# One table of slots for all engine programs, integer weights staged in three buffers, and K for two batches at once

**Trace summary.** How to read it: one execution, slowest core, us unless ns; L and a number is a source line. 1 busy time by engine, 2 the same in 40 slices (tenths; PEclk the granted TensorE clock), 3 DMA queues, 4 the chain that set the end, 5 groups by cost and what they waited for, 6 DMA issues and landing times.

```text
span 425.0 us, 9875 instructions
## 1 busy us (share of the span) xinstructions
PE 377.5 (89%) x3458; PEld 334.1 (79%) x3458; DVE 302.3 (71%) x746; ACT 262.6 (62%) x599; POOL 175.7 (41%) x304
## 2 busy tenths in 40 slices
PE   3574768889999999999999999999999989798865
PEld 3563636779898989898989898989898869696754
DVE  6754727677787878878888878787878767454752
ACT  3255464677676767676776777677767556565441
POOL 5635353253535352625353444444353432322421
PEclk9856857999999999999999999999999999899999
DMA  6979465581737362655546372717171700000000
GB/s 160 205 160 184 94 81 101 76 138 35 129 71 125 75 129 72 108 91 101 100 92 109 83 118 74 125 44 156 39 125 30 133 26 27 28 26 9 18 26 27
DMA packets 49413, 37.70 MB, mean 89 GB/s; under 512 B 21712, under 2 KB 48848, under 8 KB 49360
## 3 DMA queue, kind: packets, MB, share of 16 engines
q1 hardware_dynamic: 48032, 34.63, 43.2%
q10 hardware_dynamic: 1328, 2.36, 1.6%
HBM read 14.04 MB, written 4.19 MB: 43 GB/s over the span
## 4 chain that ended last, share of the span: by engine, by line
PE 75%; ACT 7%; DVE 6%; POOL 5%; issue 3%; DMA 2%; SPq 1%; ACTq 0%; DVEq 0%
PE ps_w L733 29%; PE ps_w L726 11%; PE ps_o L864 7%; PE ps_b L843 7%; PE ps_a L831 6%; PE ps_w L718 6%; PE ps_w L745 5%; PE ps_w L766 3%; ACT xn L440 2%; POOL rstd L345 1%; DVE hid L694 1%; ACT x L407 1%; ACT probs L458 1%; PE ps_w L752 1%; SPq L290 1%
## 5 line engine op out<-in xcount | busy, mean ns | idle before, releaser
L733 PE MATMUL ps_w<-xn2T,wg 128*128 128x256 f32 x384 | 99.2, 293 | 2.5 <-DVE hid L698 2.1
L352 POOL TENSOR_TENSOR hidT<-hid,hidT 128x256 fp32r<-128x256 f32 x80 | 58.3, 735 | 89.1 <-ACT hidT L448 89.0
L458 ACT ACTIVATE probs<-ps_b 120x512 f32<-120x512 f32 x128 | 75.4, 589 | 31.7 <-PE ps_b L843 29.8
L733 PE MATMUL ps_w<-xn2T,wu 128*128 128x256 f32 x384 | 94.1, 279 | 0.0
L624 DVE TENSOR_REDUCE negmax<-ps_a 128x4 f32<-128x480 f32 x128 | 82.2, 646 | 1.5 <-PE ps_a L831 1.5
L472 ACT ACTIVATE tanh_g<-ps_w 128x256 f32<-128x256 f32 x96 | 36.5, 380 | 64.6 <-PE ps_w L733 63.8
L733 PEld LDWEIGHTS ps_w<-xn2T,wg 128*128 128x128 f32 x384 | 72.1, 188 | 3.7 <-DVE hid L698 2.8
L733 PEld LDWEIGHTS ps_w<-xn2T,wu 128*128 128x128 f32 x384 | 72.3, 188 | 0.0
L694 DVE SCALAR_TENSOR_TENSOR hid<-tanh_g,ps_w 128x256 f32<-128x256 f32 x96 | 39.9, 416 | 31.6 <-ACT tanh_g L472 30.4
L733 PE MATMUL ps_w<-wd,hidT 128*128 128x256 f32 x384 | 57.7, 297 | 3.8 <-DVE hidT L654 2.5
L843 PE MATMUL ps_b<-qs,ks 98*120 98x256 bf16 x256 | 51.6, 283 | 7.6 <-DMA qs<-shiftT 3.8
(11 more groups left out here) (90 smaller groups left out, 634.3 us busy)
## 6 DMA issues: line engine op xcount, KB each, us to landing
qs<-q SPq DMA_DIRECT2D x96, 128.0 KB, 5.0
ks<-k SPq DMA_DIRECT2D x96, 60.0 KB, 2.4
x_tok<-x SPq DMA_DIRECT2D x16, 256.0 KB, 5.4
x_res<-x SPq DMA_DIRECT2D x16, 256.0 KB, 3.7
out<-y SPq DMA_DIRECT2D x16, 256.0 KB, 4.8
ctx_raw<-ctx SPq DMA_DIRECT2D x16, 120.0 KB, 5.4
y<-wgT ACTq DMA_DIRECT2D x1, 768.0 KB, 8.3
y<-wuT ACTq DMA_DIRECT2D x1, 768.0 KB, 4.6
```

The source lines that it names most:

```text
L352: nc.gpsimd.tensor_tensor(hidT[:, 1, f], hid[:, f % 2], hidT[:, 0, f].bitcast(F32), ALU.subtract).then_inc(hid_lo, 1)
L458: nc.scalar.activation(probs[0:NKV, e % PROBS], ps_b[0:NKV], ACT.Exp).then_inc(exp_done, 1)
L733: last = nc.tensor.matmul(dst, lhsT, rhs, start=(start and k == 0), stop=(stop and k == len(terms) - 1), skip_group_check=True)
```

**Timings so far.**

| what | before |
|---|---|
| median of three runs | 433.49 us |
| the profiled execution's own time | 427.05 us |
| its span | 425.0 us, mean granted clock 0.947 |
| TensorE (PE) busy | 377.5 us (89%) |
| VectorE (DVE) busy | 302.3 us (71%) |
| ScalarE (ACT) busy | 262.6 us (62%) |
| GpSimd (POOL) busy | 175.7 us (41%) |
| chain that ended last | PE 75%, ACT 7%, DVE 6%, POOL 5%, issue 3%, DMA 2% |

**Task.**

```python
x = x + xattn(layernorm(x), ctx, ctx, Wq, bq, Wk, bk, Wv, bv, Wo, bo, temperature)
x = x + ffn(layernorm(x), w_gate, w_up, w_down)
# xattn: softmax(Q K^T * 16**-0.5 / temperature) V, then @ Wo.T + bo
# ffn: wg, wu, wd = int32 weights / 127; (silu(x wg^T) * (x wu^T)) wd^T
```

**Patch.** All programs now walk one table of slots, 32 to a batch. `LAG` gives the slot of each operation relative to its batch, `EVERY` the distance between repetitions, `SHIFT` a correction for single batches, and `START` the slots of what happens once. The slots order the instructions within each engine; the waits between engines are semaphores as before. The three integer weights have a buffer each (`y`, `x1`, `x_res`), ScalarE converts each to fp32r in one pass, VectorE makes the residual straight from the integers, and GpSimd checks it by a sum of squares. K and its splitting run for two batches at once; its rows are still copied batch by batch. The constant rows of `ks` are set by VectorE instead of GpSimd, and the loads of the weights and of x_res are issued at other places.

```diff
-STEPS = 8
 JOBS = [
-    (0, "k", 0, 2, 0), (0, "gateup", 3, -3, 1), (0, "normT1", 0, 2, 2),
...
+    ("k", 0, -59, 3),
+    ("normT1", 0, -56, 1),
+    ("q", 0, -51, 1),
+    ("v", 0, -45, 0),
+    ("shift", 0, 9, 2),
+    ("attQ", 0, 56, 3),
+    ("attQ", 1, 56, 1),
+    ("attT", 0, 61, 3),
+    ("wo", 0, 69, 0),
+    ("normT2", 0, 84, 2),
+    ("gateup", 0, 87, 2),
...
+    ("down", 0, 113, 3),
+    ("down", 1, 118, 1),
 ]
+LAG = {
+    "load x": -103, "load ctx": -94, "stats1": -78, "rsqrt1": -75, "var1": -75, "ctx lo": -72, "ctx hi": -71,
+    "norm1": -61, "k hi": -59, "normT1 hi": -57, "k rest": -56, "normT1 lo": -55, "k rows": -52, "k mid": -46,
...
+}
+EVERY = {
+    "rsum": 1, "k rows": 4, "q rows": 1, "exp": 4, "A": 4, "B": 4, "max": 4, "pv": 16, "pv copy": 15,
...
+START = {
+    "load wv": -115, "load wo": -57, "load bv": -124, "load bo": -29, "weight q": -64, "weight o": -30,
+    "weight v": -42, "ones rows": -44, "load wg": -70, "load wu": -65, "load wd": -73, "int hi": (-42, -26, -24),
+    "int lo": (-36, -29, -20), "look": (-30, -26, 6), "tell": 31, "sum": 36, "told": 32, "read": 68,
+}
+SHIFT = {
+    "A": {3: -1, 15: -2},
...
+def when(kind, ahead, every, parts):
+
+    steps = {}
+    for n in range(BATCHES):
+        for k in range(parts):
+            steps.setdefault(TURN * n + ahead + k * every + SHIFT.get(kind, {}).get(n, 0), []).append((n, k))
+    return steps
...
 # ScalarE
-                at_least(act, gint_lo, k)
-                nc.scalar.activation(raw_f, raw_i, ACT.Copy).then_inc(gint_f, 1)
-                act.wait_ge(gint_f, k + 1)
-                nc.scalar.activation(w[:, 0].rearrange("p c n -> p (c n)"), raw_f, ACT.Copy).then_inc(gint_hi, 1)
...
+                nc.scalar.activation(w[:, 0].rearrange("p c n -> p (c n)"), raw_int[k], ACT.Copy).then_inc(gint_hi, 1)
...
 # GpSimd
-            def integer_weight_lo(k, w):
...
+            def look_for_wide(k):
+
+                pool.wait_ge(gint_lo, k + 1)
...
+                    nc.gpsimd.tensor_tensor(wide_one, piece, piece, ALU.mult).then_inc(wide_got, 1)
+                    pool.wait_ge(wide_got, done + 1)
+                    nc.gpsimd.tensor_tensor(wide_sq, wide_sq, wide_one, ALU.add).then_inc(wide_got, 1)
...
 # VectorE
-            def look_for_wide(w, k):
...
+            def integer_weight_lo(k, w):
+
+                dve.wait_ge(gint_hi, k + 1)
+                flat = w[:, 1].rearrange("p c n -> p (c n)")
+                nc.vector.tensor_tensor(flat, raw_int[k], w[:, 0].bitcast(F32).rearrange("p c n -> p (c n)"),
+                                        ALU.subtract).then_inc(gint_lo, 1)
...
 # TensorE
-                    pe.wait_ge(ctx_lo, count(n, 1, 1))
+                    pe.wait_ge(ctx_lo, n // 2 + 1)
                     for m in range(CC):
-                        last = product(ps[:, m * NKV:(m + 1) * NKV],
-                                       [(wk[:, a, c, m * P:(m + 1) * P], ctxT[:, b, c]) for a, b in PARTS for c in range(CC)])
+                        last = product(ps[:, m * 2 * NKV:(m + 1) * 2 * NKV],
+                                       [(wk[:, a, c, m * P:(m + 1) * P], ctxT[:, b, c].rearrange("p b k -> p (b k)")) for a, b in PARTS for c in range(CC)])
```

More of the change, by code:

```diff
@@ L3 @@
 from contextlib import ExitStack
+from functools import lru_cache
 F32 = mybir.dt.float32
@@ L14 @@
 RING = 3
-FIRST, LAST = -3, 18
+BATCHES = 16
+TURN = 32
+GROUPS = 8
 JOBS = [
-    (0, "k", 0, 2, 0), (0, "gateup", 3, -3, 1), (0, "normT1", 0, 2, 2),
[L21 to L27, removed]
-]
@@ L29 @@
-STEPS = 8
+    ("k", 0, -59, 3),
[9 more added lines that the diff above has]
+    ("gateup", 0, 87, 2),
+    ("gateup", 1, 89, 0),
+    ("gateup", 2, 93, 1),
+    ("gateup", 3, 97, 2),
+    ("gateup", 4, 104, 3),
+    ("gateup", 5, 106, 0),
+    ("down", 0, 113, 3),
+    ("down", 1, 118, 1),
+]
+LAG = {
[3 rows of a table added]
+    "A": -22, "max": -19, "load x_res": -11, "shift rows": -1, "bias x_res": 4, "shift hi": 10, "shift lo": 13,
+    "exp": 21, "B": 21, "pv": 34, "pv copy": 37, "rsum": 57, "att": 58, "attT hi": 62,
+    "attT lo": 64, "x1": 72, "stats2": 73, "rsqrt2": 74, "var2": 74, "norm2": 82, "normT2 hi": 83,
+    "normT2 lo": 85, "tanh": 88, "gate": 89, "hid": 90, "hid hi": 92, "hid lo": 94, "hid lo last": 111,
+    "y": 117, "store": 157,
+}
@@ new lines @@
+EVERY = {
+    "rsum": 1, "k rows": 4, "q rows": 1, "exp": 4, "A": 4, "B": 4, "max": 4, "pv": 16, "pv copy": 15,
+    "tanh": 4, "gate": 4, "hid": 4, "hid hi": 4, "hid lo": 2, "y": 4,
+}
[3 more added lines that the diff above has]
+    "int lo": (-36, -29, -20), "look": (-30, -26, 6), "tell": 31, "sum": 36, "told": 32, "read": 68,
+}
@@ new lines @@
+SHIFT = {
+    "A": {3: -1, 15: -2},
+    "B": {1: -1},
+    "att": {1: -3},
+    "attQ": {0: 3, 1: -2},
+    "attT": {0: 3},
+    "attT hi": {0: 2},
+    "ctx hi": {0: -2},
+    "ctx lo": {0: -10, 2: -9},
+    "exp": {1: -2},
+    "hid lo": {14: 3},
+    "k rest": {2: 1},
+    "k rows": {2: 1},
+    "max": {15: -1},
+    "norm1": {3: -5},
+    "normT1": {3: -4},
+    "normT1 hi": {3: -4},
+    "normT2": {14: -2},
+    "pv": {0: 2},
+    "pv copy": {1: -1},
+    "q mid": {1: 7},
+    "q rest": {0: 5},
+    "q rows": {2: -3},
+    "q third": {15: -17},
+    "rsqrt2": {15: -3},
+    "rsum": {1: -4},
+    "shift lo": {0: -1, 1: -2},
+    "stats1": {2: -6},
+    "stats2": {0: 1},
+    "wo": {14: -3},
+    "x1": {1: 1},
+}
@@ new lines, with due, jobs_at @@
+FIRST, LAST = -142, TURN * (BATCHES - 1) + 204
+@lru_cache(None)
+def when(kind, ahead, every, parts):
[4 more added lines that the diff above has]
+    return steps
+def due(kind, step, parts=1):
+    return when(kind, LAG[kind], EVERY.get(kind, 0), parts).get(step, [])
+def jobs_at(step):
+    return [(kind, idx, n, bank) for kind, idx, ahead, bank in JOBS for n, _ in when(kind, ahead, 0, 1).get(step, []) if kind != "k" or n % 2 == 0]
@@ L71, in build @@
     PROBS = 6
-    AG = H * QT // STEPS
+    AG = H * QT // GROUPS
     Q_PARTS = (0, 1, 0, 2, 0, 1)
@@ L78, in build @@
     assert CC == 2 and QT == 2 and H * 16 == C and FC == 6 and NB == 16
-    assert H == HG * STEPS and AG * NKV <= 512
+    assert H == HG * GROUPS and AG * NKV <= 512 and NB == BATCHES
     es = ExitStack()
@@ L168, in build @@
         xres_in = [sem(f"xres_in{r}") for r in range(RING)]
-        ctx_in = [sem(f"ctx_in{r}") for r in range(RING)]
+        ctx_in = [sem(f"ctx_in{r}") for r in range(2)]
         qs_in = [sem(f"qs_in{r}") for r in range(RING)]
@@ L208, in job_count @@
         def job_count(kind, idx, n):
[L210 to L224, removed]
+            return n // 2 + 1 if kind == "k" else count(n, per_batch.get(kind, 1), idx + 1)
+        before, holder = {}, {}
+        for step in range(FIRST, LAST + 1):
+            for kind, idx, n, bank in jobs_at(step):
+                before[kind, idx, n] = holder.get(bank)
+                holder[bank] = kind, idx, n
         def bank_of(kind, idx):
-            return next(ps_w[bank] for _, k, x_, _, bank in JOBS if (k, x_) == (kind, idx))
-        def hidden_chunk(i, g):
-            return (i - 2, g - 5) if g >= 5 else (i - 3, g + 3) if g <= 2 else (None, 0)
+            return next(ps_w[bank] for k, x_, _, bank in JOBS if (k, x_) == (kind, idx))
         def wait_hidden_lo(eng, n, f):
@@ L274, in _ @@
             load_weight("q", wqT)
[L275 to L298, removed]
-                    for part in range(2):
[L300 to L310, removed]
+            def stack(kind, n, part, t, dst, arrived, parts):
+                at_least(sp, b_full, count(n - RING, GROUPS, GROUPS))
+                sp.wait_ge((hi, mid, lowest)[part][kind], job_count(kind, 0, n))
+                src = t[:, part, :, n % 2] if kind == "k" else t[:, part]
+                for r in range(len(parts)):
+                    if parts[r] == part:
+                        sp.dma_start(dst[n % RING][r * D:(r + 1) * D], src).then_inc(arrived[n % RING], 16)
@@ new lines, in step @@
+            def step(i):
+                if i == START["load wv"]:
+                    load_weight("v", wvT)
+                if i == START["load wo"]:
+                    load_weight("o", woT)
+                if i == START["load bv"]:
+                    sp.dma_start(bv_row[:], row(bv).to_broadcast([P, C])).then_inc(bv_in, 16)
+                if i == START["load bo"]:
+                    sp.dma_start(bo_row[:], row(bo).to_broadcast([P, C])).then_inc(bo_in, 16)
+                for n, _ in due("load ctx", i):
+                    if n > 0 and n % 2 == 0:
+                        load_ctx(n)
+                for n, _ in due("load x", i):
+                    if n > 0:
+                        load_x(n)
+                for n, _ in due("shift rows", i):
+                    sp.wait_ge(emptied["shift"], count(n, 1, 1))
+                    for part in range(2):
```

(204 more changed lines are left out.)

329 lines of the change are left out of this document (96 added, 233 removed), and 1 row of the table LAG.

**Outcome.** New time over old: 0.9723, so faster.

The changed kernel takes 417.76 us, the median of four runs (416.34 to 418.71), beside 431.31 us for the kernel before (426.45 to 436.25). The ratio is 0.9723, with a 95% interval from 0.9665 to 0.9781. The medians differ by 13.55 us; the ratio is taken from fast runs alone and the medians are not, so it stands for a gain nearer to 12 us. The profiled execution took 416.34 us, its span is 414.2 us, at a mean granted clock of 0.974.

What follows compares the result with a forecast made beforehand. The prediction took TensorE to bound the kernel. From 433.5 us it took 7.5 (period), 10 (fill) and 4 (drain) to get 412 us; it predicted 411 us, between 396 and 424.

Steps and rivals of the forecast that it cites:

- The period: Steady part, one batch after another: K for two batches in 240-column matmuls saves 0.54 us per batch, 7.5 us in all.
- The fill: Start, before TensorE is full: converting three weights in separate buffers, check off the path, saves 11 us, less 1 us: 10.
- puts the check off the path: In the fill: the check of the weights' residuals no longer stands in series on the chain that ended last.
- 1 us set aside: In the fill: taken back for GpSimd's about twenty check passes instead of three and K coming later for two batches.
- The drain: End of the kernel, while the pipeline empties: a gain of 4 us.
- finer slots for the last batches: The reason given for the gain of 4 us at the end of the kernel.
- The other side: New order leaves TensorE waiting 1.5 us in sixteen periods, taking back 24 us: 436 us; slower by over 2% had 0.05.

**Why the prediction was right on the period and wrong on the fill.**

**The outcome in one line.** The kernel is faster (431.31 to 417.76 us between the medians, ratio 0.9723) mainly because K for two batches in one product shortens every period of a stretch in which TensorE is full; with the 120-column products put back alone the kernel took 426.22 us, so 8.46 us hang on the joined ones.

**The period (forecast 7.5 us): right.** The prediction said that TensorE is full in the steady part, and that twelve matmuls of 240 columns would cost at most 1.50 us where two times twelve of 120 cost 2.58. They cost 1.35 us. The period fell from 21.99 to 21.44 us, by 0.55 where 0.54 was forecast, and no new wait came into it. A matmul of 120 columns took 1.29 / 12 = 0.108 us on the chain, one of 240 columns 1.35 / 12 = 0.113, at a granted clock of 1.00: the number of matmuls, and hardly their columns, set the cost. Each has a weight load of its own; no run parts that load from what else a matmul costs. The Trainium skill, "TensorE: Matmul & The Clock Gate", section "LDWEIGHTS (loading the stationary operand)", gives a weight load in ns as its columns divided by 1.2, which by estimate is 107 ns for 128 columns, and its section "Back-to-back issue gap" says that the load and the matmul together set the spacing. The spacing of 0.108 us is near that figure, while the trace's own records of these loads last 0.192 us (median) and overlap; so the trace fits the rule and does not show it.

**The fill (forecast a gain of 10 us): wrong, and by sign.** The step that failed is "puts the check off the path", with 1 us set aside for GpSimd's extra passes and the later K. The first gate product came at 93.6 us instead of 89.6. The old chain was read rightly: conversion, residual and check of the three weights held it 11.2 us before the first gate product, 8.07 + 1.76 + 1.38, where the estimate was 11. But the check became twenty passes on an engine whose program also holds the low part of the next pair's context. Eleven of them, from 29.10 to 45.71 us, stood ahead of that; its high part was ready at 39.37 us, and TensorE waited 5.44 us before K of that pair. The other nine, from 50.72 to 59.79 us, stood ahead of the norm of a later batch, for which TensorE waited 3.05 us.

Without the check the kernel took 408.18 us, 9.58 less, and the first gate product came at 85.3 us, 8.3 earlier. As 0.9 us of that were there before the check began, the check cost some 7.4 us of the fill where 1 us was set aside. That run takes away both waits, so it does not say how these divide.

The rest of the forecast was too large as well: even with the check gone the fill is shorter than the old one by 4.3 us, not by 10. Other work had taken the place of the old chain. In that run it holds transfers of q's rows (4.22 + 5.71 + 5.45 = 15.38 us), the residuals of two weights on VectorE (2.04 + 1.67 us), and three memsets of 1.66 us each, which the change moved from GpSimd to VectorE, ahead of the split of the V weights that TensorE waited 9.0 us for. Asking for the integer weights later, with the check left out, brought V forward by 2.7 us and left the first gate product at 85.2 us. No run changed the memsets or the transfers, so which of them sets the fill then is open.

**The drain (forecast 4 us): right in kind, too small, and not for the reason given.** It fell from 72.8 to 66.7 us. The prediction named finer slots for the last batches; without the own lags of batches 14 and 15 the kernel took 418.61 us, so they carry little. The stretches hold nearly the same number of matmuls, 484 and 485, and show where the time went (first the kernel before, then the changed one; us of the stretch, then busy us and instructions of PE, PEld, DVE, ACT and POOL, clock, DMA share, GB/s):

```profile
352.20:425.00 72.80, 58.45 (x484) 51.52 (x482) 39.47 (x99) 33.61 (x79) 19.76 (x34) 0.97 0.07 23
```

```profile
347.50:414.20 66.70, 56.74 (x485) 50.53 (x484) 39.37 (x100) 34.45 (x81) 20.01 (x34) 0.99 0.07 21
```

It stood idle 72.80 - 58.45 = 14.35 us before and 66.70 - 56.74 = 9.96 after, and was busy 1.71 us less, at a higher clock. That the order can do as much is shown by one slot: with the first down product four slots later the drain was 75.3 us and the kernel took 434.54. Which part of the order saves the 6.1 us is not settled; taking the longest single wait out of the old drain, that for the shift rows, gave nothing clear of the scatter (432.04 us beside 432.75).

**The other side (a new wait in each period, 436 us): did not come.** The trace of the changed kernel lists no wait of TensorE from 100 to 320 us. It was near, though: that same four-slot move put 0.5 us of waiting into each period.

**The sum.** Forecast 7.5 + 10 + 4 = 21.5 us; found in the two profiles 8.7 in the middle, of which some 6.7 by K, 6.1 in the drain, and -4.0 in the fill. The forecast subtracted from 433.5 us, the median of three runs; a fourth run made it 431.31. The time of 417.76 us lies in the range from 396 to 424 only because the range was wide enough for a fill that gains nothing.

**What to carry to other kernels.**

When work is taken off a chain by giving it to an engine that looks idle, list what that engine has to deliver in the same stretch, in its program order: an average of 41% in the kernel before said nothing of the 17 us in which GpSimd was full after the change. Where TensorE is full from some point on, a delay ahead of that point is paid in full at the end, so the fill deserves the same count as the period. Small products that share their weights are worth joining when the spacing of the matmuls hardly depends on their columns.

**What the runs showed of the hardware.**

GpSimd and VectorE slowed each other. In the changed kernel VectorE took 1.41 us for the low part of one weight and 2.59 for another, while GpSimd's squares and sums took 2.66 and 2.44 us; with GpSimd's check left out the same two took 0.69 and 1.75, and once VectorE had left these operations GpSimd's took 1.27 and 1.04 in the changed kernel itself (VectorE's rows, the changed kernel first):

```profile
29.39 1.41 DVE L599 TENSOR_TENSOR wo<-probs,wo 128x512 fp32r<-128x512 f32 x1
30.73 2.59 DVE L666 TENSOR_TENSOR wu<-x,wu 128x1536 fp32r<-128x1536 int32 x1
```

```profile
28.44 0.69 DVE L599 TENSOR_TENSOR wo<-probs,wo 128x512 fp32r<-128x512 f32 x1
29.05 1.75 DVE L666 TENSOR_TENSOR wu<-x,wu 128x1536 fp32r<-128x1536 int32 x1
```

The Trainium skill, "SBUF — State Buffer", section "Who interferes with whom", says that a VectorE instruction with two SBUF inputs contends with a GpSimd instruction that reads SBUF, and that one blocks the other. The trace agrees that they contend; its records overlap and both are longer, so it does not show that one stood still.

The work behind a short idle time of TensorE ran slower once. In the drain of the kernel before TensorE waited 2.27 us, and the twelve matmuls behind the wait took 2.91 us where the same product takes 1.67 at 198.24 us, at a clock of 1.00; the granted clock from 366 to 370 us was 0.58, near the lower of the two levels, 1.2 GHz:

```profile
366.80 0.68 PE L843 MATMUL ps_b<-qs,ks 98*120 98x256 bf16 x2 [2.27 <-DMA qs<-shiftT]
367.13 2.91 PE L733 MATMUL ps_w<-wd,hidT 128*128 128x256 f32 x12
```
